# Shared projections for four heads in the second attention, and a rearranged start and end of the first

## The diff under test

In the second attention, the queries of four heads are projected by one product and their keys by another, once for heads 0 to 3 and once for 4 to 7. ScalarE copies each head's 32 query rows to the same rows of a buffer of its own, `qT[i]`, zero elsewhere, and the 128 key rows in one copy to `kT`. Weights are read where setup put them; only the input is staged. In the first attention, setup gathers the tiles of one pair instead of two, the other gathers are placed anew between GpSimd's other operations, pair 0 is finished up to its maxima before pair 1 begins, and at the end the last pair's outputs are turned before the second norm of the pair before.

```diff
-            for tile in range(4 * T):
+            for tile in range(2 * T):
...
-            pool.wait_ge(gathered, 4 * T * 16)
+            pool.wait_ge(gathered, 2 * T * 16)
...
             embed(0)
-            embed(1)
-            reciprocal_root(0, var1, rstd1, 0)
-            reciprocal_root(0, var1, rstd1, 1)
-            gather(2, range(TILES))
-            embed(2)
-            gather(3, range(TILES))
-            for n in range(PAIRS):
+            for n in range(3):
+                gather(n + 1, range(2))
+                reciprocal_root(0, var1, rstd1, n)
+                gather(n + 1, range(2, TILES))
+                embed(n + 1)
+            gather(4, range(2))
+            for n in range(1, PAIRS):
+                if n + 2 < PAIRS:
+                    reciprocal_root(0, var1, rstd1, n + 2)
+                if n + 3 < PAIRS:
+                    gather(n + 3, range(2, 6))
+                reciprocal_root(1, var2, rstd2, n - 1)
+                if n + 3 < PAIRS:
+                    gather(n + 3, range(6, TILES))
+                    embed(n + 3)
                 if n >= 2:
                     save_normed(n - 2)
-                if n + 3 < PAIRS:
-                    embed(n + 3)
                 if n + 4 < PAIRS:
-                    gather(n + 4, range(T))
-                if n + 2 < PAIRS:
-                    reciprocal_root(0, var1, rstd1, n + 2)
-                if n + 4 < PAIRS:
-                    gather(n + 4, range(T, TILES))
-                if n:
-                    reciprocal_root(1, var2, rstd2, n - 1)
+                    gather(n + 4, range(2))
...
+            for k in range(T):
+                maxima(0, k)
             stats1(1)
-            maxima(0, 0)
-            maxima(0, 1)
-            for n in range(PAIRS):
+            norm1(1)
+            scale_values(0)
+            maxima(1, 0)
+            maxima(1, 1)
+            stats1(2)
+            for n in range(1, PAIRS):
                 if n + 1 < PAIRS:
                     norm1(n + 1)
                 maxima(n, 2)
...
                 maxima(n, 3)
                 if n + 2 < PAIRS:
                     stats1(n + 2)
-                if n:
-                    add_outputs(n - 1)
-                    stats2(n - 1)
+                add_outputs(n - 1)
+                stats2(n - 1)
...
-                if n + 1 < PAIRS:
+                if n and n + 1 < PAIRS:
                     tokens(n + 1)
                 score(n, 2)
                 score(n, 3)
                 if n:
                     tokens_first(n - 1)
+                else:
+                    tokens(1)
+                if n == PAIRS - 1:
+                    second_features(n - 2)
                 if n + 1 < PAIRS:
                     mix(n + 1)
                     score(n + 1, 0)
                     score(n + 1, 1)
                 apply(n)
-                if n >= 2:
+                if 2 <= n < PAIRS - 1:
                     second_features(n - 2)
                 if n + 1 < PAIRS:
                     project_values(n + 1)
+            tokens_first(PAIRS - 1)
             second_features(PAIRS - 2)
-            tokens_first(PAIRS - 1)
             second_features(PAIRS - 1)
...
-            for n in range(PAIRS):
+            for k in range(T):
+                weigh(0, k)
+            copy_xT(1)
+            copy_mixT(1)
+            for n in range(1, PAIRS):
                 weigh(n, 0)
                 if n >= 3:
                     copy_x2T(n - 3)
                 weigh(n, 1)
-                if n:
-                    copy_oT(n - 1)
+                copy_oT(n - 1)
                 if n + 1 < PAIRS:
                     copy_xT(n + 1)
                 weigh(n, 2)
...
                     copy_mixT(n + 1)
                 weigh(n, 3)
             copy_x2T(PAIRS - 3)
+            copy_oT(PAIRS - 1)
             copy_x2T(PAIRS - 2)
-            copy_oT(PAIRS - 1)
...
-        qT, kT = sb2("qT", [P, S]), sb2("kT", [P, S])
+        qT, kT = [sb(f"qT{i}", [P, S]) for i in range(4)], sb("kT", [P, S])
...
+        FOUR = 4 * T + 2
+        O_CREDIT, S_CREDIT = 2 * T, 2
+        def score_use(b, hh, j):
+            return (b * 2 + hh // 4) * FOUR + 2 + hh % 4 * T + j
...
+            def stage_x(b, c):
+                sp.dma_start(x_in[c][0:D, :], t["normedT"][0:D, bass.ds(b * S, S)]).then_inc(staged[c], 16)
+            def stage(b, hh, first, last):
                 u = hh % 2
-                sp.wait_ge(s_copied, (b * H + hh + 1) * RING)
-                sp.dma_start(w_qk[u][:, :], t["w_qk"][:, hh, :]).then_inc(staged[u], 16)
-                sp.dma_start(x_in[u][0:D, :], t["normedT"][0:D, bass.ds(b * S, S)]).then_inc(staged[u], 16)
-                if u == 0:
-                    sp.dma_start(w_vm[:, :, :], t["w_vm"][:, hh:hh + 2, :]).then_inc(staged[u], 16)
+                if hh == 0:
+                    if not first:
+                        sp.wait_ge(values_ps, b * 4)
+                    stage_x(b, 1)
+                elif hh == 4 and not last:
+                    sp.wait_ge(values_ps, b * 4 + 2)
+                    stage_x(b + 1, 0)
                 sp.wait_ge(pv_done, (b * H + hh + 1) * T)
                 sp.dma_start(vals[u][0:M, T, 0:HD], t["mem_v"][:, hh, :]).then_inc(mem_staged[u], 16)
-            def batch(b, first=False, second=False):
+            def batch(b, first=False, second=False, last=False):
...
-            def project(n, u, turns):
-                pe.wait_ge(staged[u], turns * STAGED[u])
-                pe.wait_ge(s_copied, n * RING - 1 + S_CREDIT)
-                nc.tensor.matmul(ps_s[u][0:2 * HD, :], w_qk[u][:, :], x_in[u][:, :], start=True, stop=True) \
-                    .then_inc(s_ps, 1)
-            def project_values():
+            def project(b, c):
+                four = slice(c * 4 * HD, (c + 1) * 4 * HD)
+                pe.wait_ge(staged[c], b * 16 + 16)
+                pe.wait_ge(s_copied, (b * 2 + c) * FOUR - 1 + S_CREDIT)
+                nc.tensor.matmul(ps_s[0][:, :], t["w_q"][:, four], x_in[c][:, :], start=True, stop=True).then_inc(s_ps, 1)
+                pe.wait_ge(s_copied, (b * 2 + c) * FOUR + S_CREDIT)
+                nc.tensor.matmul(ps_s[1][:, :], t["w_k"][:, four], x_in[c][:, :], start=True, stop=True).then_inc(s_ps, 1)
+            def project_values(hh):
+                two = t["w_vm"][:, hh:hh + 2, :].rearrange("p h c -> p (h c)")
                 for j in range(T):
-                    last = nc.tensor.matmul(ps_v[:, OW + j * 2 * VM:OW + (j + 1) * 2 * VM], x_in[0][:, j * P:(j + 1) * P],
-                                            w_vm[:, :, :].rearrange("p h c -> p (h c)"), start=True, stop=True)
+                    last = nc.tensor.matmul(ps_v[:, OW + j * 2 * VM:OW + (j + 1) * 2 * VM],
+                                            x_in[hh // 4][:, j * P:(j + 1) * P], two, start=True, stop=True)
                 last.then_inc(values_ps, 1)
-            def score(n, u, j):
-                pe.wait_ge(s_copied, n * RING + max(j, 1) + S_CREDIT)
-                nc.tensor.matmul(ps_s[(u + j + 1) % 2][:, :], qT[u][:, j * P:(j + 1) * P], kT[u][:, :],
+            def score(b, hh, j):
+                use = score_use(b, hh, j)
+                pe.wait_ge(s_copied, use - 1 + (hh % 4 == 0 and j == 0) + S_CREDIT)
+                nc.tensor.matmul(ps_s[j % 2][:, :], qT[hh % 4][:, j * P:(j + 1) * P], kT[:, :],
                                  start=True, stop=True).then_inc(s_ps, 1)
...
-                    if turns_ahead is not None and j + 1 == T:
-                        project(n + 2, u, turns_ahead)
-                        if u == 0:
-                            pe.wait_ge(v_copied, n + 2)
-                            project_values()
+                    if ahead and u == 0 and j + 1 == T:
+                        if hh == 2:
+                            project(b, 1)
+                        elif hh == 6:
+                            project(b + 1, 0)
...
-            def copy_qk(n, u):
-                act.wait_ge(s_ps, n * RING + 1)
-                nc.scalar.activation(qT[u][0:HD, :], ps_s[u][0:HD, :], ACT.Copy)
-                nc.scalar.activation(kT[u][0:HD, :], ps_s[u][HD:2 * HD, :], ACT.Copy).then_inc(s_copied, 1)
+            def copy_qk(b, c):
+                act.wait_ge(s_ps, (b * 2 + c) * FOUR + 1)
+                for i in range(4):
+                    ours = slice(i * HD, (i + 1) * HD)
+                    last = nc.scalar.activation(qT[i][ours, :], ps_s[0][ours, :], ACT.Copy)
+                last.then_inc(s_copied, 1)
+                act.wait_ge(s_ps, (b * 2 + c) * FOUR + 2)
+                nc.scalar.activation(kT[:, :], ps_s[1][:, :], ACT.Copy).then_inc(s_copied, 1)
             def copy_outputs(n):
...
-                if ahead:
-                    copy_qk(n + 2, u)
+                if hh == 2:
+                    copy_qk(b, 1)
+                elif hh == 6 and ahead:
+                    copy_qk(b + 1, 0)
```

(97 more changed lines are left out.)

## What the kernel has to compute

```python
h = embed(x, W)                                   # rows of W.T; zero where x == 0
h = h + attn0(layernorm(h))                       # one head, softmax over the queries (axis 1)
h = h + experts(layernorm(h))                     # routed per batch, top 2 of 8
h = h + attn1(layernorm(h))                       # 8 heads, below
h = h + ffn(layernorm(h))                         # routed per batch, 2 layers

def attn1(x):                                     # b=16, n=512, h=8, hd=32, m=4 memory keys
    q, k, v = split(x @ w_qkv + b_qkv)            # each b, h, n, hd
    k, v = concat([k, mem_k]), concat([v, mem_v]) # s = n + m = 516
    scores = einsum('bhnd,bhsd->bhns', q, k) * hd ** -0.5 * scale
    scores = where(diagonal, -max, scores)
    vk = top_k(scores, 32)[..., -1:]
    attn = softmax(where(scores < vk, -max, scores))
    return heads_together(attn @ v) @ w_proj + b_proj
```

## The kernel as it stood

| | before |
|---|---|
| median of 3 runs | 2597.78 us |
| profiled execution, its time | 2589.25 us |
| profiled execution, its span | 2587.5 us |
| VectorE (DVE) busy | 2323.8 us, 90% |
| TensorE (PE) busy | 2080.9 us, 80% |
| GpSimd (POOL) busy | 1936.2 us, 75% |
| ScalarE (ACT) busy | 1800.6 us, 70% |
| setup and first attention | 0 to about 217 us |
| router and experts | about 220 to 362 us |
| second attention and last block | about 362 to 2587 us |

### Profiler output for the unedited kernel

The page is one execution under the profiler, slowest core; times in us unless marked ns, Lnnn a source line. Parts: engine busy times, 40 slices in busy tenths (PEclk is TensorE's granted clock), DMA queues, the critical chain, the costliest instruction groups (busy, mean ns, idle before and its releaser), DMA issues.

```text
span 2587.5 us, 47962 instructions
## 1 busy us (share of the span) xinstructions
PE 2080.9 (80%) x11402; PEld 1239.3 (48%) x11402; DVE 2323.8 (90%) x8692; ACT 1800.6 (70%) x3653; POOL 1936.2 (75%) x3018
## 2 busy tenths in 40 slices
PE   3673757888888888888888888888888888888885
PEld 1231324555555555555554555454555555555553
DVE  3662969999999999999999999999999999999993
ACT  2342327778787877777777777787877777877774
POOL 6721437888888888888888888888888888887883
PEclk9786879999999999999999999999999999999997
DMA  1000000000000000000000000000000000000000
GB/s 36 16 1 10 21 11 8 11 19 11 20 7 20 10 20 10 18 10 20 10 18 11 9 18 10 20 10 17 10 20 10 20 8 20 10 20 10 21 8 13
DMA packets 58339, 36.82 MB, mean 14 GB/s; under 512 B 37960, under 2 KB 48716, under 8 KB 58285
## 3 DMA queue, kind: packets, MB, share of 16 engines
q1 hardware_dynamic: 55363, 33.53, 5.6%
q0 software_dynamic: 2048, 2.10, 0.4%
q10 hardware_dynamic: 874, 0.58, 0.1%
HBM read 13.91 MB, written 2.10 MB: 6 GB/s over the span
## 4 chain that ended last, share of the span: by engine, by line
DVE 34%; PE 20%; POOL 11%; issue 9%; ACT 7%; SPq 3%; DMA 1%; POOLq 0%; DVEq 0%; ACTq 0%
DVE c_largest L1539 9%; DVE c_left L1537 8%; PE c_ps_o L1066 7%; PE c_ps_s L1047 6%; DVE c_greater L1500 4%; DVE c_left_lesser L1529 4%; POOL c_masked L1461 3%; DVE c_greater L1527 3%; DVE c_greater L1531 3%; DVE c_largest L1541 3%; POOL c_lesser L1380 2%; PE c_ps_t L1054 2%; ACT c_scores L1230 2%; SPq L989 1%; ACT c_expT L1245 1%
## 5 line engine op out<-in xcount | busy, mean ns | idle before, releaser
L1066 PE MATMUL c_ps_o<-c_expT,c_vals 128*33 128x128 f32 x5120 | 670.2, 279 | 239.4 <-ACT c_expT L1245 237.6
L1066 PEld LDWEIGHTS c_ps_o<-c_expT,c_vals 128*33 128x33 f32 x5120 | 528.4, 112 | 518.1 <-ACT c_expT L1245 492.8
L1461 POOL TENSOR_TENSOR c_masked<-c_scores,c_masked 128x516 f32<-128x516 f32 x512 | 655.7, 1281 | 140.0 <-ACT c_masked L1235 127.8
L1047 PE MATMUL c_ps_s<-c_kT,c_qT 128*128 128x512 f32 x1024 | 560.6, 631 | 51.3 <-ACT c_kT L1207 49.8
L1235 ACT ACTIVATE c_masked<-c_scores,c_shift 128x516 f32<-128x516 f32 x512 | 370.1, 723 | 305.6 <-POOL c_shift L1454 305.6
L1537 DVE MATCH_REPLACE8 c_left<-c_largest,c_left 128x274 f32<-128x274 f32 x1024 | 434.9, 425 | 0.0
L1539 DVE MAX8 c_largest<-c_left 128x8 f32<-128x274 f32 x1024 | 433.9, 424 | 0.0
L1380 POOL TENSOR_TENSOR c_lesser<-c_both,c_greater 128x258 int32<-128x258 int32 x512 | 375.1, 733 | 42.2 <-DVE c_greater L1500 2.8
L1240 ACT ACTIVATE c_masked<-c_masked,c_shift 128x516 f32<-128x516 f32 x512 | 370.5, 724 | 36.5 <-POOL c_masked L1461 36.3
L1372 POOL TENSOR_TENSOR c_both<-c_scores 128x258 int32<-128x258 int32 x512 | 360.7, 705 | 42.7
L1230 ACT ACTIVATE c_scores<-c_ps_s 128x512 f32<-128x512 f32 x512 | 300.9, 588 | 129.3 <-PE c_ps_s L1047 129.2
(11 more groups left out here) (188 smaller groups left out, 2802.5 us busy)
## 6 DMA issues: line engine op xcount, KB each, us to landing
c_x_in<-normedT SPq DMA_DIRECT2D x128, 128.0 KB
c_w_routed<-in_w_routed SPq DMA_DIRECT2D x64, 129.0 KB, 2.1
c_w_qk<-w_qk SPq DMA_DIRECT2D x128, 16.2 KB
c_vals<-mem_v SPq DMA_DIRECT2D x128, 0.5 KB
out<-c_result SPq DMA_DIRECT2D x16, 128.0 KB, 2.0
c_w_vm<-w_vm SPq DMA_DIRECT2D x64, 18.3 KB
e_w<-in_w_b SPq DMA_DIRECT2D x32, 32.5 KB, 1.9
hidden<-in_table,token_ids POOLq DMA_INDIRECT x64
```

The costliest lines, as they stand in the source:

```text
L1047: nc.tensor.matmul(ps_s[(u + j + 1) % 2][:, :], qT[u][:, j * P:(j + 1) * P], kT[u][:, :], start=True, stop=True).then_inc(s_ps, 1)
L1066: last = nc.tensor.matmul(ps_o[0:HV, j * P:(j + 1) * P], vals[u][:, c, :], expT[j % 2][:, c, :], start=(c == 0), stop=(c == T))
L1461: nc.gpsimd.tensor_tensor(masked[j % 2][:, :], scores[u][:, j, :], masked[j % 2][:, :], ALU.subtract) \
```

## Timing with the edit

Run time went down by 1.8%.

The kernel takes 2551.12 us after the change (median of 4 runs, 2550.34 to 2552.48) against 2596.57 us before (4 runs, 2594.69 to 2600.97): a ratio of 0.9823, 95% interval 0.9806 to 0.984, about 45 us faster. The profiled executions had spans of 2587.5 and 2548.6 us, 38.9 us apart; the one of before, at 2589.25 us, was the fastest of its kernel seen here, so the traces show a little less than the medians.

What follows compares the result with a forecast made beforehand. The prediction took VectorE to bound the second attention, where nearly all the time goes. It summed 15 us from the first attention and 7 us from the second to 22 us, giving 2576 us, range 2557 to 2593.

Steps and rivals of the forecast that it cites:

- The first attention, 15 us: First attention: earlier start, pair 2 earlier and a new order at the end together give 15 us.
- setup 11.3 us earlier (9 forecast): Setup: with eight gathers instead of sixteen, the first attention starts about 9 us earlier; waits of pair 1 return most.
- the norm of pair 2 14.3 us (11 forecast): First attention: VectorE's 14.35 us wait for a reciprocal root behind gathers shrinks; together, pair 2 some 11 us earlier.
- the end 5.6 us (4 forecast): End of first attention: the new order saves about 4 of 7 us between the last product and its addition.
- VectorE bounds the second attention, its work unchanged: Second attention: searches for the largest scores keep VectorE busy, only 45.5 us lost in 53 waits; nothing added to it.
- Staging counts as nothing: Second attention: the smaller staging transfers were not waited for in the steady state, so they count as nothing.
- That engine doesn't bound, so I count on a part of the 45.5 us alone: 7 us: Second attention: ScalarE's copies drop from eight to five per four heads, some 56 us in all, yet gain only 7 us.
- The way to a slower kernel: Second attention: five-copy bursts, 1.8 us longer, delaying VectorE at all 31 boundaries lose 55 us, about 2638 us; slower: chance 0.08.

## Review

### Why the prediction was right in kind and wrong in size

The forecast was 2576 us (2557 to 2593), 22 us faster: 15 us from the first attention and 7 us from the second. Measured were 2551.1 us, about 45 us faster, below the range.

- *The first attention, 15 us: right.* The router started 16.4 us earlier (204.34 instead of 220.75), and a kernel with the new first attention but the old head-by-head projections was 16.1 us faster. The parts were each somewhat larger than forecast: setup 11.3 us earlier (9 forecast), the norm of pair 2 14.3 us (11 forecast), the end 5.6 us (4 forecast). That the sum still came near is in part luck: of the 14.3 us at pair 2 only 11.5 were left at the last product, a loss that the forecast didn't have.
- *VectorE bounds the second attention, its work unchanged: right in the main.* It is busy for 91% of the span after, with the same instructions. But a fifth of the chain that ended last was TensorE's before, and one of VectorE's instructions became shorter (below).
- *Staging counts as nothing: right.* With the new staging alone, beside the new first attention, the batches of the second attention took 136.3 us on average against 135.5. The reason given, that nothing waited for the transfers, was not so: TensorE waited 10.2 us for them in the kernel before, 14 times, and the batches were no shorter without these waits.
- *The step that failed: "That engine doesn't bound, so I count on a part of the 45.5 us alone: 7 us".* That engine is ScalarE, and 45.5 us is what VectorE waited for masked scores. The second attention gave 22.8 us in the traces. The term took VectorE's marked waits for all that could be won, and ScalarE's idle time for a sign that its copies cost little. Neither held. With two copies of about 0.62 us put back at six head boundaries of eight, 190 in all, in a kernel whose ScalarE is idle over a quarter of the time, and with nothing waiting for them, the kernel took 2588.9 us, 37.8 us more: 0.2 us a copy, part of it in TensorE's clock, which fell 25 times instead of 8. With 90 copies fewer than the change has it took 2531.2 us, 20 us less: 0.22 us a copy. The change itself leaves out 96 copies (256 became 160), which at 0.2 to 0.22 us is an estimated 19 to 21 us of the 22.8. So the main cause in the second attention is ScalarE's copies of the projected queries and keys: an engine with idle time, whose copies still reached VectorE. TensorE's products alone, put back, cost 6 us. The wait of the next head's scores for the copies belongs to it too, but its share isn't measured: with copies, products and that wait put back the changed kernel took 2641.6 us, 58.6 us more than the kernel with the old projections and the new first attention (2583.0 us), so this run costs more than what the change took away.
- *Where those 22.8 us were.* 12.8 us are idle time of VectorE, and of these only 7.9 us are waits for scores between 380 and 2460 us (46.5 and 38.6 us), about the stretch that the forecast had looked at. 9.6 us were in no wait at all: the one VectorE instruction that reads fresh scores took 463 ns on average instead of 478, while fewer of them started inside an operation of GpSimd (182 of 512 instead of 230; inside the addition of the same scores 53 instead of 182). Counted where it doesn't overlap its neighbours, it gave 9.6 us. The Trainium skill ("SBUF — State Buffer", section "SBUF: two separate sides") says that VectorE and GpSimd take a shared pair of ports by a lock for a whole instruction, and that a VectorE operation with two SBUF inputs against a GpSimd operation that reads SBUF is such a case. The trace agrees: 0.41 us on average outside, 0.56 us inside. In the kernel before, the 35 that started 0.1 to 0.2 us into GpSimd's addition of 0.64 us all ended 0.92 to 0.93 us after the addition's start, whenever they had started; in the 23 cases in which both started within 0.05 us, VectorE's took 0.40 us and the addition 0.94 us.
- *The other view of the same time.* Over batches 3 to 15 the traces differ by 20.1 us (1762.0 and 1741.9). 13 x 0.7 us = 9.1 us are the difference of batches that no fall of TensorE's clock lengthened (134.4 and 133.7 us); the other 11 us are batches in which it fell to 1.2 GHz: they cost some 15 us before (up to 136.9 us a batch) and some 4 us after. Of 60 places in the kernel before at which TensorE waited for ScalarE's key copy and 1.28 us for its next copy, 15 were followed by a fall; all 60 lie where the change left no copies, and at its own 30 such places 3 were. The forecast had no term for the clock. The Trainium skill ("TensorE: Matmul & The Clock Gate", section "What's actually happening") has activity release a throttle that is the default; the falls behind waits are in line with this. So is a kernel that became 31 us faster (2672.3 to 2641.6) when TensorE got six more products a batch, though ScalarE's wait for these products was added with them.
- *The way to a slower kernel: real, and too large.* It had five copies in one burst cost 1.8 us at all 31 boundaries, 55 us. With three of the four query copies left out, 1.8 us of ScalarE's time, the kernel got 20 us back (2531.2 us), 0.66 us a burst: the burst does delay VectorE, but not in full. The burst at the end of head 6 made a new wait of 1.07 us a batch; at the end of head 2 the wait was there before, and fell from 1.07 to 0.77 us.

What stays open: the medians differ by some 6 us more than the spans. The profiled execution of before was its fastest, at a mean granted clock of 0.952; over 20 other executions of the kernel before, the time goes from 2590.4 us at a mean granted clock of 0.951 to 2606.6 us at 0.945, so its typical execution had more of the slower clock than its trace shows. That the clock makes up all of the 31 us is argued from its average, not isolated. And each projection also took a turn of the two PSUM buffers that the scores go through, eight turns a batch before and four after; no run puts these turns back by themselves.

### What to carry to other kernels

An engine that is idle for a quarter of the time can still set the pace, if its instructions stand in one order with a ring that the bounding engine waits on: price a copy by what stands behind it in its queue, and by who waits for it, not by the engine's busy share. When the bounding engine's waits are summed, look at its own instructions as well: the same instruction may be longer in one place than in another. And compare repetitions of one loop in the same trace: batches of 134.4 and 136.9 us of one program pointed to a clock that no sum of durations contains. When work is put back to test a cause, compare with the kernel before as well as with the changed one: if it ends up slower than both, it has tested more than the change took away.

### What the runs showed of the hardware

- A kernel with more work on TensorE was the faster one: 2672.3 us without a spare product of two times 256 columns at six boundaries a batch, 2641.6 us with it and with ScalarE's wait for it, at mean granted clocks of 0.919 and 0.936.
- TensorE's clock fell from 2.4 to 1.2 GHz behind waits of 0.61 and 1.28 us that stood close together (the mean was 0.58 in the 4 us from 1061 us, behind one such pair), and products took up to 1.8 times as long there. Of 60 such pairs of waits 15 were followed by a fall.
- A VectorE maximum of two halves of a row, alone 0.41 us, took up to 0.93 us when it started inside an operation of GpSimd; started within 0.05 us of GpSimd's addition of the same scores, it took its 0.40 us and the addition 0.94 us instead of 0.64.
- ScalarE's copy of 128 rows of 512 from PSUM took 597 ns on average and one of 32 rows 584 ns, so one copy of keys for four heads costs as much as one for a single head.
